# Decays of a state-space mixer: the causal mask moved from TensorE's exponents to ScalarE's Relu and VectorE's B C

## What was changed

TensorE no longer adds `far` times `after`. ScalarE reads the bare exponents from PSUM with Relu of their negation, so that the positive ones (j > i) become zero, and takes Exp of the negated result in place, in SBUF, over all eight heads of the chunk at once; it waits for its own Relu by a semaphore between them. VectorE multiplies B C of both chunks by the 0/1 matrix `upto` (j up to i) once per half-step, and the products with the decays wait for that. The constants `far` and `after` are no longer loaded into the mixer and rounded; `upto` stays for the whole mixer.

```diff
 def exponents(b, i, c):
     ...
-    for half_heads in range(2):
-        pe.matmul(Q(b, 2 + half_heads)[:, :].rearrange("p (h i) -> p h i", h=4), far[:, :],
-                  after[:, :].unsqueeze(1).to_broadcast([P, 4, P]), start=True, stop=False,
-                  skip_group_check=True)
     for half_heads in range(2):
         heads = slice(half_heads * 4, half_heads * 4 + 4)
         last = pe.matmul(Q(b, 2 + half_heads)[:, :], ends_j[c][:, :],
                          ends_i[c][:, heads, :].rearrange("p h i -> p (h i)"),
-                         start=False, stop=True, skip_group_check=True)
+                         start=True, stop=True)
     last.then_inc(dec_ps[b], 1)
 ...
 def decays(b, i, c):
     ...
     for half_heads in range(2):
         last = act.activation(
             dec[b][:, c, 4 * half_heads:4 * half_heads + 4, :].rearrange("p h i -> p (h i)"),
-            Q(b, 2 + half_heads)[:, :], ACT.Exp)
-    last.then_inc(dec_done[b], 1)
+            Q(b, 2 + half_heads)[:, :], ACT.Relu, scale=-1.0)
+    last.then_inc(fall_done[b], 1)
+    act.wait_ge(fall_done[b], CH * i + c + 1)
+    every = dec[b][:, c, :, :].rearrange("p h i -> p (h i)")
+    act.activation(every, every, ACT.Exp, scale=-1.0).then_inc(dec_done[b], 1)
 ...
+def mask_bc(b, i):
+    dve.wait_ge(btok_done[b], i + 1)
+    dve.tensor_tensor(bg[b][:, 1, :, :], bg[b][:, 1, :, :],
+                      upto[:, :].unsqueeze(1).to_broadcast([P, CH, P]),
+                      ALU.mult).then_inc(masked_done[b], 1)
+
 def times_decay(b, i, c):
     dve.wait_ge(dec_done[b], CH * i + c + 1)
-    dve.wait_ge(btok_done[b], i + 1)
+    dve.wait_ge(masked_done[b], i + 1)
     ...
     if second:
+        mask_bc(*second)
         times_decay(*second, 0)
```

More of the change, by code:

```diff
@@ L50 @@
 EROWS = PIECES * (H + 1)
-FAR = -2.0 ** 100
 SERIES = [1.0 / (2 * n + 1) for n in range(8, -1, -1)]
@@ L142, in stand_alone, with prepare_tokens @@
     eng.sem_inc(counter, 1)
-def prepare_tokens(nc, sem, t, mod, gate_b_row, gate_ln, ident, minus_half, bank, win, wout, wglu, after, far, convw,
+def prepare_tokens(nc, sem, t, mod, gate_b_row, gate_ln, ident, minus_half, bank, win, wout, wglu, upto, convw,
                    convb, skip_w, glub, route_consts, h_dram, par_dram, cs_dram):
@@ L167, in prepare_tokens @@
         dcol = sb("dcol", [P, KI])
-        upto = sb("upto", [P, P])
         after_raw = sb("after_raw", [P, P])
-        far_raw = sb("far_raw", [P, P])
         ones_out = sb("ones_out", [P, P], F32R)
@@ L226, in prepare_tokens @@
         OUT_PIECE = KD
-        consts = [(w_dt, "W_dt"), (rms, "rms_w"), (upto, "upto"), (after_raw, "after"), (far_raw, "far"), (convw, "conv_w"),
+        consts = [(w_dt, "W_dt"), (rms, "rms_w"), (upto, "upto"), (after_raw, "after"), (convw, "conv_w"),
                   (convb, "conv_b"), (dtb, "dt_bias"), (negA, "A_log"), (dcol, "D_col"), (glub, "glu_b")] + route_consts
@@ L272, in _ @@
                 every = cs_dram.rearrange("b s c p h i -> (b s c p) h i")[:, H, :]
-                sp.wait_ge(rounded, 3)
+                sp.wait_ge(rounded, 1)
                 for n in range(NB * STEPS * CH * PIECES // P):
@@ L378, in _ @@
                 act.wait_ge(c_in, CONSTS)
-                for src, dst in ((after_raw, after), (far_raw, far), (ones, ones_out)):
-                    act.activation(dst[:, :], src[:, :], ACT.Copy).then_inc(rounded, 1)
+                act.activation(ones_out[:, :], ones[:, :], ACT.Copy).then_inc(rounded, 1)
                 act.activation(negA[:, :], negA[:, :], ACT.Exp).then_inc(negA_done, 1)
@@ L566, in mixer @@
         wglu = [sb(f"wglu_{h}", [P, KD, 2 * D], F32R) for h in ("hi", "lo")]
-        after = sb("after", [P, P], F32R)
-        far = sb("far", [P, P], F32R)
+        upto = sb("upto", [P, P])
         convw = sb("convw", [P, MC, TAPS])
@@ L578, in mixer @@
         tail_of = kept("tail_of", [P, MT, TOPK, 2])
-        prepare_tokens(nc, sem, t, mod, gate_b_row, gate_ln, ident, minus_half, bank, win, wout, wglu, after, far,
+        prepare_tokens(nc, sem, t, mod, gate_b_row, gate_ln, ident, minus_half, bank, win, wout, wglu, upto,
                        convw, convb, skip_w, glub,
@@ L668, in mixer @@
         btok_done = sems("btok_done", 1)
+        masked_done = sems("masked_done", 1)
+        fall_done = sems("fall_done", CH)
         dec_ps = sems("dec_ps", CH)
@@ L2260, in host_layout @@
         "ones": np.ones((P, P), np.float32),
-        "far": np.eye(P, dtype=np.float32) * np.float32(FAR),
         "minus_head": np.broadcast_to(-(np.arange(EROWS)[:, None] % (H + 1) == np.arange(H)[None, :]
```

## The program it belongs to

```python
A = -jnp.exp(A_log)
def step(h, inp):
    dti, xi, Bi, Ci = inp
    dA = jnp.exp(dti * A)
    h = h * dA[:, :, None, None] + dti[:, :, None, None] * xi[..., None] * Bi[:, None, None, :]
    y = jnp.einsum('bhpn,bn->bhp', h, Ci)
    return (h, y)
_, ys = jax.lax.scan(step, h0, (dt_t, x_t, B_t, C_t))
```

## The kernel as it stood

| what | before |
|---|---|
| median of 3 runs | 1903.38 us |
| the profiled execution, its own time | 1900.42 us |
| its span in the trace | 1898.6 us |
| busy share: PE, PEld, DVE, ACT, POOL | 85%, 73%, 70%, 59%, 52% |
| busy in the stretch 600 to 880 us: PE, DVE, ACT (us of 280) | 261.74, 239.84, 199.07 |

### Profiler output for the unedited kernel

How to read it: one execution, slowest core, us unless ns; L and a number is a source line. 1 busy time by engine, 2 the same in 40 slices (tenths; PEclk the granted TensorE clock), 3 DMA queues, 4 the chain that set the end, 5 groups by cost and what they waited for, 6 DMA issues and landing times. The chain is left out here.

```text
span 1898.6 us, 36221 instructions
## 1 busy us (share of the span) xinstructions
PE 1612.8 (85%) x10868; PEld 1392.1 (73%) x10868; DVE 1337.4 (70%) x3293; ACT 1113.9 (59%) x2270; POOL 986.3 (52%) x938
## 2 busy tenths in 40 slices
PE   6752899999999999999999999741999999994777
PEld 6752677877777777777777777631999999993554
DVE  6641688888888888888888888643555555553777
ACT  2322576776767676776767676533777777771221
POOL 1200343465656556565656656644566666664432
PEclk8555999999999999999999999855999999997999
DMA  7413011121212212221212212136766666647985
GB/s 255 155 55 111 15 41 34 44 76 59 81 61 70 72 60 71 65 77 59 77 65 70 72 60 71 62 114 223 234 202 213 213 201 212 213 140 281 334 295 206
DMA packets 143770, 238.15 MB, mean 125 GB/s; under 512 B 25484, under 2 KB 90252, under 8 KB 143024
## 3 DMA queue, kind: packets, MB, share of 16 engines
q1 hardware_dynamic: 118240, 166.33, 27.6%
q0 software_dynamic: 25344, 69.50, 10.0%
HBM read 130.51 MB, written 109.48 MB: 126 GB/s over the span
## 5 line engine op out<-in xcount | busy, mean ns | idle before, releaser
L2005 POOL DMA_INDIRECT ys_dram<-byo,bids x272 | 260.8, 959 | 143.3 <-ACT byo L1934 100.3
L1362 DVE SCALAR_TENSOR_TENSOR cv<-xc,convw,cv 128x256 f32<-128x256 f32 x576 | 300.4, 589 | 42.0 <-ACT cv L1222 42.0
L913 POOL DMA_INDIRECT xs_dram<-rows,dest x256 | 260.4, 1017 | 77.6 <-issue 68.2
L1967 DVE TENSOR_TENSOR bff<-bgs,bank 128x256 f32<-128x256 f32 x136 | 57.3, 421 | 148.4 <-ACT bgs L1917 148.4
L134 PE MATMUL bank<-wh,bhh 128*128 x544 | 154.4, 284 | 0.3 <-DVE bhl L1958 0.3
L136 PE MATMUL bank<-wh,bhl 128*128 x544 | 154.1, 283 | 0.0
L135 PE MATMUL bank<-wl,bhh 128*128 x544 | 153.7, 283 | 0.0
L134 PE MATMUL bank<-hTh,win_hi 128*128 128x256 f32 x384 | 116.6, 304 | 43.2 <-POOL hTl L1547 39.8
L1261 ACT ACTIVATE xdt<-yy 128x512 f32<-128x512 f32 x64 | 40.2, 629 | 158.7 <-POOL yy L1560 158.7
L1560 POOL TENSOR_TENSOR yy<-yy,zs 128x512 f32<-128x512 f32 x64 | 87.9, 1373 | 71.4 <-DVE yy L1403 70.9
L1934 ACT ACTIVATE byo<-bank,bws 128x256 f32<-128x256 f32 x272 | 114.1, 471 | 17.3 <-PE bank L136 1.4
(11 more groups left out here) (262 smaller groups left out, 5346.6 us busy)
## 6 DMA issues: line engine op xcount, KB each, us to landing
bx<-xs_dram SPq DMA_DIRECT2D x272, 129.0 KB
cy<-ys_dram SPq DMA_DIRECT2D x32, 1024.0 KB, 8.5
px<-in_x SPq DMA_DIRECT2D x16, 512.0 KB, 3.6
h_t<-phT SPq DMA_DIRECT2D x16, 512.0 KB, 4.1
hT<-h_t SPq DMA_DIRECT2D x32, 256.0 KB, 2.7
xr<-in_x SPq DMA_DIRECT2D x32, 256.0 KB, 2.7
x_dram<-xr SPq DMA_DIRECT2D x32, 256.0 KB, 2.0
h_dram<-h SPq DMA_DIRECT2D x32, 256.0 KB, 2.6
```

What stands on the lines that cost most here:

```text
L913: pool.indirect_dma_start(out=xs_dram[:, :], out_offset=bass.IndirectOffsetOnAxis(ap=dest[p][:, CH * b + c, k:k + 1], axis=0), in_=rows[b] ...
L1362: dve.scalar_tensor_tensor(cv[b][:, m, :], xc[b][:, m, tap:tap + GROUP], convw[:, m, tap:tap + 1], cv[b][:, m, :], ALU.mult, ALU.add).then ...
L2005: pool.indirect_dma_start(out=ys_dram[:, :], out_offset=bass.IndirectOffsetOnAxis(ap=ids[u % XBUF][:, n:n + 1], axis=0), in_=yo[u % YBUF][ ...
```

## On the chip

New time over old: 1.0259, so slower.

The changed kernel takes 1953.1 us, the median of 8 runs (1947.96 to 1955.64), beside 1902.37 us for the kernel before on the same chip. The ratio is 1.0259, with a 95% interval of 1.0243 to 1.0275: 50.7 us longer, a mean of 1.6 us for each of 32 half-steps. The forecast was 1937 us, with 1913 to 1958 as its range. The profiled execution's span grew from 1898.6 to 1952.3 us; the mean granted clock of TensorE stayed (0.923 before, 0.921 after). From the first to the last of the 32 products with the decays of chunk 0 the traces have 1010.3 us before and 1060.0 after, so nearly all of the difference lies in the mixer's half-steps.

A forecast was written before the change was run, and what follows sets the result against it. The prediction took the mixer's half-steps to be bound around the decays by ScalarE and TensorE in step: 0.65 us left of ScalarE's delay plus 0.4 us of mask, 1.05 us times 32, 34 us, giving 1937 us (1913 to 1958).

The forecast's parts named there:

- The four removed products are worth nothing: TensorE's products with `far` per half-step: removing 1.1 to 1.2 us of work was to bring nearly nothing at the end.
- the rival by which TensorE's work sets the half-step: Mixer: ScalarE's additions vanish in idle time, 1.15 us comes back 32 times, about 1867 us; over 0.3% faster, chance 0.07.
- ScalarE's delay and the slack for y: Second decays 1.75 us later; TensorE's wait for y (gated unit's output, before its transpose) absorbs 1.1, leaving 0.65 us.
- The mask at 0.4 us: VectorE's masking of 256 elements per partition, ahead of the first product with the decays: 0.4 us per half-step.
- The forecast of 34 us: Whole mixer: ScalarE's remaining delay and VectorE's mask together add 1.05 us a half-step, 34 us in 32.
- One half-step times 32: Mixer: 1.05 us added per half-step, taken for all 32, with y's slack from 27.6 us in 25 half-steps.

## Looking back

### Why the prediction was right in its direction and 16 us short

The main cause of the 50.7 us: the decays and the mask lie on the chain that sets the half-step, and TensorE's saved time does not. By runs, ScalarE's second step costs 16.7 us, the mask's own time about 19 us, and about 18 us come from a collision, VectorE's product with the decays being held up by GpSimd's decay of the state. (These sizes come from separate runs and make 54 us; their 95% intervals are 3 to 5 us to either side, so the difference to 50.7 tells nothing.) To cost that much the collision needs both steps: with the mask alone it costs 8 us, since it then comes about in only about half of the half-steps.

**The four removed products are worth nothing: right.** The prediction held that the exponents of the first chunk are early anyway and that ScalarE releases TensorE in the second. With the products removed alone, and the exponential in one step, the kernel took 1907.16 us beside 1902.98, 4 us longer, where the rival by which TensorE's work sets the half-step asked for 37 us less. TensorE's busy time in 280 us in the middle of the mixer fell from 261.7 to 253.1 us. Between 400 and 1300 us its wait for normalized tokens, right behind the exponents of the first chunk, grew from 12.4 to 25.9 us, and its wait for the second decays, ahead of the token-major B, from 1.6 to 12.8. So in the second chunk one reading was a little off: in the kernel before TensorE came to the token-major B just as the decays were done, 0.14 us behind them, and waited for them once in 25 half-steps; once the products are gone it waits in all 25.

**ScalarE's delay and the slack for y: right within 0.2 us in the mean.** The prediction put the second decays 1.75 us later, let 1.1 us of that vanish in TensorE's wait for y, and kept 0.65 us a half-step. From the last Silu to the token-major B the trace has 7.10 us in place of 5.53, so 1.57 us later; the wait for y, 27.6 us in 25 half-steps, fell to 0.3 us. With ScalarE's two steps alone the kernel took 16.7 us more, 0.52 us in each of 32 half-steps. The Exp over 1024 elements took 1.06 us, as the SBUF copy of 1.05 us had suggested. Its table is still loaded once a half-step, 1.28 us, now between Relu and Exp. The Trainium skill, "ScalarE: Activation LUTs", section "Table sets: the hidden batching unit", says that cheap functions such as Relu are in every set; the trace agrees, with 32 loads of 1283 ns at the decays before and after.

**The mask at 0.4 us: its size was right, the step from it to the sum was not.** This is the step that failed: the prediction counted the mask as a quarter of a product of 1024 elements with some overhead, 0.4 us in front of the product with the decays, and took that product for unchanged, without a look at GpSimd's decay of the state beside it. The mask took 0.42 us, and 0.52 us from its start to that of the product. But the product of chunk 0, which had taken 1.23 us, took 2.26 to 2.39 us in 23 of the 32 half-steps and 1.88 to 2.03 in six more. In the kernel before it started 0.64 us ahead of GpSimd's decay of the state in every second half-step of the middle, and there GpSimd's operation was the one held up, at 1.48 us instead of 1.05; in the others GpSimd's operation came 2.1 us behind and met nothing. In the 23 half-steps the product now starts 0.11 to 0.25 us ahead, and VectorE is the one that is held up. A shift of half a microsecond turned over which of the two waits.

With GpSimd's operation made to wait for the product, the changed kernel took 1935.27 us, 32.3 us over the kernel before, the product took its 1.23 us again, and TensorE's wait for it fell from 25.9 to 0.3 us. In the kernel before the same wait changed nothing (1904.09 beside 1902.82 us), though it makes GpSimd's operation end about 0.3 us later in every second half-step: so a delay of GpSimd's is cheap there, and in the changed kernel it is VectorE's that the wait took away. The forecast of 34 us is close to these 32.3, in part by luck: it had 21 us for ScalarE, where 16.7 were measured, and 13 us for the mask, where 19.3 were measured without the collision.

The Trainium skill, "SBUF — State Buffer", section "Who interferes with whom", states that a VectorE instruction with two SBUF inputs contends with a GpSimd instruction that reads SBUF. In its section "SBUF: two separate sides" the same page of the Trainium skill states that whichever of the two starts first gets the shared ports for the whole instruction, while the other fully blocks. Both operations here read two SBUF tensors, and the trace agrees with the blocking as a whole: the product of 2.27 us ended 1.10 us after GpSimd's operation, nearly the 1.23 us that it takes alone. The trace does not let one read the winner from the starts: here the product lost although its record starts 0.12 us before GpSimd's.

**One half-step times 32.** The prediction took one kind of half-step and the mean slack of 25. Measured from one start of the token-major B to the next, the first four half-steps took 31.0 to 31.5 us before and 33.4 to 34.9 after: in these TensorE does not wait for y in the kernel before, so nothing could take up the delay. In the middle, half-steps of 33.2 us, with 1.4 us of idle TensorE ahead of y, became 34.4, and those of 32.1 us, with 0.2 us, became 33.9. With ScalarE's two steps alone the first four took 32.7 to 33.2 us, the middle ones 33.2 and 32.7. So of ScalarE's delay about 1.7 us, nothing and 0.6 us stayed in the three kinds, and that 0.65 us came out right in the mean (0.52) is in part luck: by the slack alone, 1.4 us would have stayed in the last kind. Where the rest was taken up there was not settled.

### What to carry to other kernels

An engine that the profile shows busy for 261.7 of 280 us can still have nothing to gain: before trading its work for another engine's, see what it would wait for next at the place of the change. When an operation is put in front of another on VectorE, look at what GpSimd does in that window: operations of both that read SBUF can hold each other up by almost a whole operation (1.23 became 2.27 us here), and an added wait that keeps them apart can be worth more than it costs (18 us here). Slack read from the waits is spent once and differs from one kind of step to the next; subtracting its mean gave the right sum here, not the right half-steps.

### What the runs showed that had not been expected

A VectorE product of two SBUF tensors of 1024 elements took 1.23 us alone and 2.26 to 2.39 us where GpSimd's 1.05 us product of 512 elements held it up, although the record of GpSimd's starts 0.11 to 0.25 us later. Which of the two gives way isn't read from the starts of their records, and not from the mask in front either. In the second half-step of the changed kernel the product comes right behind the mask, leads by 0.22 us and keeps its 1.23 us; in one half-step of the kernel before, without any mask, it leads by 0.46 us and takes 2.61. The rows, 238 to 242 us of the changed kernel and 652 to 655 us of the kernel before:

```profile
238.88 0.42 DVE L1383 TENSOR_TENSOR bg<-bg,upto 128x256 f32<-128x256 f32 x1
239.41 1.23 DVE L1390 TENSOR_TENSOR dec<-dec,bg 128x1024 f32<-128x1024 f32 x1
...
239.63 1.90 POOL L1557 TENSOR_TENSOR state<-state,par 128x512 f32<-128x512 f32 x1 [8.75 <-PE bank L1094]
```

```profile
652.02 0.96 POOL L913 DMA_INDIRECT xs_dram<-rows,dest  x1 [0.30 <-issue]
...
652.54 2.61 DVE L1388 TENSOR_TENSOR dec<-dec,bg 128x1024 f32<-128x1024 f32 x1
653.00 1.05 POOL L1554 TENSOR_TENSOR state<-state,par 128x512 f32<-128x512 f32 x1
```

In these traces, wherever VectorE lost with its record ahead, GpSimd's operation starts within 0.03 us of the end of another GpSimd instruction, as in the second set of rows; where GpSimd had been idle for longer, VectorE won with leads from 0.07 us on. It may be that GpSimd's operation stood ready there before its record starts, but behind another GpSimd instruction VectorE also won, with leads of 0.43 us and more. What decides was not settled.
